# Filling the first areas of three passes by engine copies, and spreading one batch's comparisons

**Profiler page.** The page is one execution under the profiler, slowest core; times in us unless marked ns, Lnnn a source line. Parts: engine busy times, 40 slices in busy tenths (PEclk is TensorE's granted clock), DMA queues, the critical chain, the costliest instruction groups (busy, mean ns, idle before and its releaser), DMA issues.

```text
span 408.6 us, 13889 instructions; the slowest of 8 cores (401.6 to 408.6 us)
## 1 busy us (share of the span) xinstructions
PE 287.9 (70%) x5728; PEld 219.8 (54%) x5728; DVE 235.7 (58%) x830; ACT 127.7 (31%) x387; POOL 148.9 (36%) x294
## 2 busy tenths in 40 slices
PE   0022361476878794889959898428999999759995
PEld 0022261365856784779856787305666666416441
DVE  6997985799467884668353699351322242236101
ACT  0911401112445453566433657301111111102111
POOL 0672304474599655685365746121000000000000
PEclk9999856656988896899968999857888898956889
DMA  2387001523067501650068788819699999999940
GB/s 31 34 213 231 1 4 13 62 33 42 3 96 117 96 6 23 109 70 4 4 107 196 178 185 230 278 37 271 179 273 272 296 268 290 264 259 262 271 127 13
DMA packets 153348, 55.63 MB, mean 136 GB/s; under 512 B 103171, under 2 KB 138223, under 8 KB 153286
## 3 DMA queue, kind: packets, MB, share of 16 engines
q1 hardware_dynamic: 145574, 54.57, 54.4%
q10 hardware_dynamic: 7712, 0.19, 1.2%
HBM read 48.70 MB, written 0.26 MB: 120 GB/s over the span
## 4 chain that ended last, share of the span: by engine, by line
PE 52%; DVE 17%; issue 8%; POOL 7%; ACT 3%; DMA 2%; SPq 2%; POOLq 0%; DVEq 0%; ACTq 0%
PE ps_qk L1366 8%; PE ps_t L897 5%; PE ps_acc L1426 5%; PE ps_v L1386 4%; PE ps_acc L989 2%; PE ps_acc L1650 2%; DVE ring L1035 2%; DVE ring L1022 2%; PE ps_qk L1637 2%; PE ps_v L989 2%; DVE tie L1025 2%; POOL ring_vo L629 2%; SPq L649 2%; DVE pt L1121 1%; PE ps_qk L956 1%
## 5 line engine op out<-in xcount | busy, mean ns | idle before, releaser
L757 POOL TENSOR_TENSOR pn<-e,oz 128x480 f32<-128x480 f32 x44 | 45.0, 1023 | 3.4
L744 POOL TENSOR_TENSOR e<-fs,mx 128x160 f32<-128x160 f32 x44 | 21.0, 476 | 48.9 <-DVE mx L1106 48.9
L1121 DVE STREAM_TRANSPOSE pt<-pn 128x512 f32<-128x512 f32 x44 | 30.9, 703 | 9.0 <-POOL pn L757 7.6
L817 ACT ACTIVATE e<-e 128x160 f32<-128x160 f32 x44 | 14.8, 336 | 61.2 <-POOL e L744 61.2
L1614 POOL MEMSET e_mhalf<- 64x1 f32 x1 | 0.1, 98 | 87.1 <-DVE x L1557 87.1
L1102 DVE TENSOR_REDUCE fs<-ps_qk 128x160 f32<-128x480 f32 x22 | 14.3, 652 | 21.4 <-PE ps_qk L956 21.3
L966 PE MATMUL ps_pt<-wc,ring 128*128 128x32 f16 (+1 forms) x352 | 25.0, 189 | 1.7 <-ACT ys L812 1.4
L966 PE MATMUL ps_o<-wc,ring 128*128 128x32 f16 (+1 forms) x352 | 25.2, 192 | 0.5 <-issue 0.5
L967 PE MATMUL ps_pt<-wc,ring 128*128 128x32 f16 (+1 forms) x352 | 25.0, 190 | 0.3 <-issue 0.3
L967 PE MATMUL ps_o<-wc,ring 128*128 128x32 f16 (+1 forms) x352 | 25.1, 192 | 0.0
L1366 PE MATMUL ps_qk<-ring,a_hT 128*64 128x256 f32 x192 | 24.3, 410 | 0.5 <-ACT a_hT L1482 0.5
(11 more groups left out here) (353 smaller groups left out, 791.0 us busy)
## 6 DMA issues: line engine op xcount, KB each, us to landing
ring<-L_attn_wkv SPq DMA_DIRECT2D x48, 256.0 KB, 5.6
ring<-L_ffn_ew SPq DMA_DIRECT2D x48, 256.0 KB, 6.2
ring<-L_attn_wq SPq DMA_DIRECT2D x24, 256.0 KB, 4.8
ring<-L_attn_wo SPq DMA_DIRECT2D x24, 256.0 KB, 6.3
ring<-ring_vo SPq DMA_DIRECT2D x40, 64.0 KB, 2.5
ring<-dif SPq DMA_DIRECT2D x40, 64.0 KB, 3.3
ring_qk<-L_attn_wq SPq DMA_DIRECT2D x8, 256.0 KB, 5.3
ring_qk<-L_attn_wkv SPq DMA_DIRECT2D x8, 256.0 KB, 3.8
```

The costliest lines, as they stand in the source:

```text
L744: pool.tensor_tensor(e[:, x % 3, :, :], fs[:, x % 2, :, :], mx[:, x % 2, :].unsqueeze(2).to_broadcast([P, GB, K]), ALU.subtract).then_inc( ...
L757: pool.tensor_tensor(pn[:, x % 2, :, 0:PB * K].rearrange("p u (i k) -> p u i k", i=PB), e[:, x % 3, :, :].unsqueeze(2).to_broadcast([P, GB ...
L1121: dve.transpose(pt[:, x % 2, :], pn[:, x % 2, :, :].rearrange("p u c -> p (u c)")).then_inc(S["pt_ready"], 1)
```

**Old kernel.**

| what | value |
|---|---|
| time, median of 3 (lowest, highest) | 404.05 us (403.9, 410.17) |
| profiled execution: own time | 410.32 us |
| profiled execution: span of the slowest core | 408.6 us |
| PE / DVE / ACT / POOL busy in the span | 70% / 58% / 31% / 36% |
| chain that ended last, by engine | PE 52%, DVE 17%, issue 8%, POOL 7%, ACT 3%, DMA 2%, SPq 2% |

**Computes.**

```python
inds_sorted = _sorted_indices(coords)                 # 4 orders: argsort of 4 space-filling keys
inds_list = [_window_inds(s) for s in inds_sorted]    # 10 neighbours along each order
def _get_graph_features(feats, inds_list, perm, W, b):
    neigh = gather(feats, inds)                       # per order: N x 10 x C
    gf = concatenate([center, neigh - center])        # the differences
    qh = x16.reshape(B * N, k, nheads, 32)            # 10 x 10 attention per point and head, in f16
    attn = softmax(einsum('bihd,bjhd->bhij', qh, qh) / sqrt(32))
    out = einsum('bhij,bjhd->bihd', attn, qh)
    return out @ W.T + b
g1 = _get_graph_features(f0, inds_list, perm1, W_lin1, b_lin1)
feats1 = lrelu(instance_norm(W_conv1 @ g1)).max(-1)
g2 = _get_graph_features(feats1, inds_list, perm2, W_lin2, b_lin2)
feats2 = lrelu(instance_norm(W_conv2 @ g2)).max(-1)
```

**Modification.** In the passes whose first chunk is 0, 6 and 9 (passes 0, 2 and 3), part 0 of the first area, for the first two steps, is written by copies: DVE takes heads 0 and 1, ACT heads 2 and 3. The four DMAs of that part are gone, and the scores of those steps wait for the copies. Differences 0 and 1 of chunk 0 go to DVE, 2 and 3 stay on POOL. Of batch 1's four comparisons one instead of two runs ahead of step 0, and the others follow one to a slot in slots 0 to 2, each with its `ties` on POOL; ranks and one-hots of batch 1 go from slots 2 and 3 to 4 and 5, the sort for pass 1 from slot 4 to slot 6, and the edges and differences of pass 1 to later slots.

```diff
-DVE_PIECES = {0: (1, 3), B * CHUNKS: (0, 1, 2, 3), (B + 1) * CHUNKS: (0, 1, 2, 3)}
+DVE_PIECES = {0: (0, 1), B * CHUNKS: (0, 1, 2, 3), (B + 1) * CHUNKS: (0, 1, 2, 3)}
+FILLED = (0, B * CHUNKS, (B + 1) * CHUNKS)
...
-    put("dve", 0, "compare", 1, 2)
-    put("dve", 0, "compare", 1, 3)
-    put("pe", 1, "count_ranks", 1)
-    put("dve", 2, "ranks", 1)
+    for i in range(1, NC):
+        put("dve", i - 1, "compare", 1, i)
+    for i in range(NC):
+        put("pool", i, "ties", 1, i)
+    put("pe", 3, "count_ranks", 1)
+    put("dve", 4, "ranks", 1)
     put("pe", 0, "transpose_input", 1)
     put("dve", 1, "split", 1)
     for c in range(METHODS):
-        put("dve", 2 + c // 2, "one_hot", 1, c)
-    sorts = (None, 4, first[2] - SORT, first[3] - SORT)
+        put("dve", 4 + c // 2, "one_hot", 1, c)
+    sorts = (None, 6, first[2] - SORT, first[3] - SORT)
...
         elif q == CHUNKS:
-            slots = (6, 6, 7, 7)
+            slots = (8, 8, 9, 9)
+        elif q == CHUNKS + 1:
+            slots = (10, 11, 11, 12)
+        elif q == CHUNKS + 2:
+            slots = (12, 13, 14)
...
+            if q in FILLED and i < PART:
+                put("act", s, "fill_area", q, i)
...
+    def fill(eng, copy, q, i, heads):
+        b = q // CHUNKS % B
+        if q >= AREAS:
+            eng.wait_ge(S["y_ready"], units(chunk_end(q - AREAS)))
+        if i == 0:
+            eng.wait_ge(S["edges_done"], q // CHUNKS + 1)
+        for h in heads:
+            rows = slice(32 * h, 32 * h + 32)
+            out, src = area[q % AREAS][rows, i * GB:(i + 1) * GB, h, :], dif[b][rows, i * GB:(i + 1) * GB, :]
+            last = copy(out, src)
+        return last
...
         def chunk(q, part):
+            if q in FILLED and part == 0:
+                return
...
+        def fill_area(q, i):
+            act.wait_ge(S["dve_dif_ready"], pieces_of(q, i, True))
+            fill(act, lambda out, src: act.activation(out, src, ACT.Copy), q, i, (2, 3)).then_inc(S["act_filled"], 1)
...
         ext_copy(0)
+        for i in range(PART):
+            fill_area(0, i)
...
-            pe.wait_ge(chunk_ready[q % AREAS][gi // PART], 16 * GH * (q // AREAS + 1))
+            if q in FILLED and gi < PART:
+                pe.wait_ge(S["dve_filled"], filled(q, gi))
+                pe.wait_ge(S["act_filled"], filled(q, gi))
+            else:
+                pe.wait_ge(chunk_ready[q % AREAS][gi // PART], 16 * GH * landed(q, gi // PART))
...
             difference(dve, q, i).then_inc(S["dve_dif_ready"], 1)
+            if q in FILLED and i < PART:
+                dve.wait_ge(S["dve_dif_ready"], pieces_of(q, i, True))
+                fill(dve, dve.tensor_copy, q, i, (0, 1)).then_inc(S["dve_filled"], 1)
...
-        for i in range(2):
-            compare(1, i)
+        compare(1, 0)
         for i in DVE_PIECES[0]:
             differences(0, i)
```

More of the change, by code:

```diff
@@ L429, in _, with filled, landed @@
             link.settle()
-DVE_PIECES = {0: (1, 3), B * CHUNKS: (0, 1, 2, 3), (B + 1) * CHUNKS: (0, 1, 2, 3)}
+DVE_PIECES = {0: (0, 1), B * CHUNKS: (0, 1, 2, 3), (B + 1) * CHUNKS: (0, 1, 2, 3)}
+FILLED = (0, B * CHUNKS, (B + 1) * CHUNKS)
+def filled(q, i):
+    return PART * FILLED.index(q) + i + 1
+def landed(q, part):
+    return sum(c % AREAS == q % AREAS and not (part == 0 and c in FILLED) for c in range(q + 1))
 def pieces(q):
@@ L512, in side_tasks @@
             put("dve" if i in DVE_PIECES.get(q, ()) else "pool", s, "differences", q, i)
-            if (q, i) == (1, 1):
-                put("pool", s, "ties", 1)
+            if q in FILLED and i < PART:
+                put("act", s, "fill_area", q, i)
     for p in range(PASSES):
@@ L591, in cross_attention @@
         "input_transposed", "split_ready", "sorted_in_psum", "sorted_copied", "sorted_t_in_psum", "ext_ready", "edges_written", "edges_done",
-        "dif_ready", "dve_dif_ready", "ctr16_ready",
+        "dif_ready", "dve_dif_ready", "dve_filled", "act_filled", "ctr16_ready",
         "s12_ready", "totals_ready", "var_ready", "rstd_ready", "norm_ready", "ctr1_in_psum", "ctr1_ready",
@@ L632, in difference @@
                                  ALU.subtract)
+    def fill(eng, copy, q, i, heads):
[9 more added lines that the diff above has]
+        return last
     def sync_program(sp):
         def chunk(q, part):
+            if q in FILLED and part == 0:
+                return
             first = q % CHUNKS * CHUNK
             lo, hi = part * PART, min(pieces(q), (part + 1) * PART)
-            if q % CHUNKS == part == 0:
+            if q % CHUNKS == 0 and part == (q in FILLED):
                 sp.wait_ge(S["edges_done"], q // CHUNKS + 1)
@@ L643, in chunk @@
             sp.wait_ge(S["dve_dif_ready"], pieces_of(q, hi - 1, True))
-            if q >= AREAS and part == 0:
+            if q >= AREAS and part == (q in FILLED):
                 sp.wait_ge(S["y_ready"], units(chunk_end(q - AREAS)))
@@ L699, in gpsimd_program, with ties @@
             pool.wait_ge(S["zero_ready"], h + 1)
[L701 to L707, removed]
+        def ties(b, i):
+            pool.wait_ge(S["compared"], NC * b + i + 1)
+            t = tie[:, i, :, :]
+            pool.affine_select(out=t, in_=t, compare_op=ALU.is_gt, fill=0.0, base=0, pattern=[[0, METHODS], [1, P]],
+                               channel_multiplier=-1).then_inc(S["ties_ready"], 1)
         def norms(p):
@@ L759, in expand @@
                                oz[:, x % 2, :, :].unsqueeze(3).to_broadcast([P, GB, PB, K]), ALU.mult).then_inc(S["probs_ready"], 1)
-        ties(0)
+        for i in range(NC):
+            ties(0, i)
         edges(0)
@@ L846, in scalar_program @@
             for task in AT["act"].get(s, ()):
-                {"sorted_copy": sorted_copy, "ext_copy": ext_copy, "ctr1_copy": ctr1_copy, "ctr16_copy": ctr16_copy}[task[0]](*task[1:])
+                {"fill_area": fill_area, "sorted_copy": sorted_copy, "ext_copy": ext_copy, "ctr1_copy": ctr1_copy, "ctr16_copy": ctr16_copy}[task[0]](*task[1:])
     def tensor_program(pe):
```

**Predicted.** The prediction took TensorE's wait for the first area to bound the openings and DVE to limit pass 0. Of 11 us at most, pass 0 netted nothing and 1.5 and 2 us survived: 404.05 - 3.5 = 400.5 us, range 395 to 405.5.

**After the run.** Run time went up by 2.2%.

The changed kernel took 415.94 us (median of 4, 413.62 to 423.29) against 407.08 us before in the same comparison: ratio 1.0215, 95% interval 1.0146 to 1.0284, slower by about 9 us. The prediction had 400.5 us and a small gain. One of the four, 423.29 us, ran with a lower TensorE clock on one die than on the other and is left out of the ratio.

The account below looks back on a forecast made before the run.

Parts of the forecast that it names:

- Each opening comes 3.5 to 4.4 us earlier: Openings filled by copies: pass 0 about 4.4 us earlier, passes 2 and 3 about 3.5 us each, 11 us at most.
- 1.2 estimated: First area at an opening: a fill by copies takes about 1.2 us after the edges, from a 0.60 us ACT copy.
- Pass 0 nets nothing: Pass 0: its 4.4 us earlier opening is taken back by DVE's moved comparison and the later sort; nothing net.
- The term of 3.0 us: Pass 0, behind the first fold: the comparison moved out of TensorE's shadow adds 3.0 us where DVE limits.
- The late slots of ranks, one-hots and sort: Pass 0: one-hots two steps later make sort, POOL edges and pass 1's opening store late; pass 1 may wait.
- strongest way to slower, 409 us: Pass 1 waits 5 us longer than pass 0 gained; blocked DVE and ACT cancel the other openings' gains: 409 us.
- 1.5 and 2 us of the fills in passes 2 and 3 survive: Openings of passes 2 and 3: of 3.5 us gained at each, 1.5 and 2 us remain.
- The hold on ACT and DVE: Before passes 2 and 3: fills delay DVE's fold and ACT's copies of the last step, leaving 1.5 and 2 us.
- both terms that were taken back: Pass 0's gain of 4.4 us falls to nothing net; passes 2 and 3 keep 1.5 and 2 of 3.5 us each.

**Why the prediction was wrong.**

The main cause of the outcome: inside pass 0 TensorE stands 14.6 us for batch 1's ties, on all 8 cores, where it stood 6.1 before. (A tie is the mask that POOL lays over a comparison for equal keys.) The count of batch 1's ranks stands in TensorE's own order in front of step 4, and it needs the last tie. The change put one comparison more behind the start of step 0, one to a slot, so that DVE ended the last one at 91.3 us (83.6 before); its tie, in POOL's slot 3 behind a softmax, ended at 93.8 (84.3 before). The second pass opened 5.5 us later although the first opened 4.9 earlier.

With the new slots and no fill the time was 1.0202 of before (1.0140 to 1.0265), against 1.0215 (1.0146 to 1.0284) for the whole change. With the whole change, but a second comparison ahead of step 0, TensorE still waited 11.5 us: the last comparison ended 6.8 us earlier, and its tie, left in slot 3, started 7.0 us after it. The second pass opened 2.0 us earlier than with the whole change, pass 3 lost that again, and the time stayed at 1.0214 (1.0151 to 1.0277). With the ties in POOL's slots 0 and 1 as well, the wait was 3.5 us and the time 1.0039 (1.0001 to 1.0076). So it takes both, the earlier comparison and the earlier ties. The early ties alone were not run; as the last tie of the changed kernel started 1.9 us after its comparison had ended, an estimate from these rows is that they alone save no more than about 2 us.

Point by point:

- *Each opening comes 3.5 to 4.4 us earlier.* This held. Pass 0 opened 4.9 us earlier. With the fills and the old slots it was 4.0; with the new slots and no fill pass 0 opened 1.3 us earlier too, so the comparison that left its place ahead of step 0 had a share. The gap to the first step of passes 2 and 3 fell from 8.0 and 7.5 us to 4.1 and 4.0. A fill took 1.26 us on ACT, 1.2 estimated; on DVE it took 2.05 us beside POOL and 0.58 alone, which the sum did not have.
- *Pass 0 nets nothing: the moved comparison costs 3.0 us on DVE, and the later sort delays pass 1.* This step failed: pass 0 netted -5.5 us, as 10.4 us were lost inside it. DVE was the limit, as the prediction said, but only up to the last comparison: it shows no idle time from 66.4 to 93.2 us, then idles 3.87 us. The term of 3.0 us was too small, since the moved comparison took 5.8 us beside POOL. Above all the sum had no wait of TensorE for the ties: the prediction did not look for what stands in TensorE's order in front of the next step. The late slots of ranks, one-hots and sort, which it feared, cost only 2.1 us (pass 1 opens at 118.0 with early comparison and ties, at 115.9 with the old slots). The prediction's strongest way to slower, 409 us, named a late pass 1, but by the wrong wait.
- *1.5 and 2 us of the fills in passes 2 and 3 survive.* This failed too: nothing survived. From the opening of pass 1 to the last step of pass 3 it took 130.4 us with no fill, 130.9 with passes 0 and 2 filled, 134.1 with all three. So the fill of pass 2 brought -0.5 us and that of pass 3 -3.2 us. Inside pass 2, from its first step to its last, 37.8 us became 41.5 with its fill; inside pass 3, 39.1 became 46.4. The hold on ACT and DVE was named, but not followed to what they feed. In the first step of pass 3 TensorE stood 2.83 us for ACT's copy of the step before, and DVE's late differences sent the next stores out late, with weight loads ahead of them in SyncE's one queue. With all four differences written ahead of DVE's fills, the steps of pass 3 from the third on took 28.0 us instead of 30.7 (27.6 before), while the first two gaps stayed long; the time did not show it. With the fill of pass 3 taken out the time was 1.0117 (1.0060 to 1.0175).
- *The whole.* The fills alone, in the old slots, made no measurable difference: 1.0029 (0.9989 to 1.0069). Pass 3 opened 7.0 us earlier than before and took 8.1 us longer to its last step.

The range of 395 to 405.5 us missed 415.94, since in the sum both terms that were taken back were bounded by the gain of the opening, as if a hold could at worst cancel it. Here the wait put into TensorE's order cost more than the wait that the fill removed.

**What to carry to other kernels.**

When work moves to later slots, follow each engine's own order from it: a task that TensorE runs between two steps, and that needs the last result of the moved work, stops every step behind it. A copy that replaces a DMA is paid for in what stands behind it on the copying engine; here that also sent later stores out late, behind bulk loads in a queue that issues in order. Spread work only up to the point at which its last piece is needed, and read that point from the consumer's order, not from the producer's load.

**What the runs showed of the hardware.**

In the rows of pass 0 a DVE copy or comparison that stood beside a long POOL operation took about as long as that operation. The fill's copy took 1.02 us while POOL wrote differences and 0.29 us alone (2.05 and 0.58 for two), in the opening of pass 0. The same is seen in the comparison moved behind step 0, on DVE and POOL:

```profile
71.99 3.09 POOL L647 TENSOR_TENSOR ring_vo<-ext,ctr 128x480 f16<-128x480 f32 x3
...
72.01 1.15 DVE L1065 TENSOR_SCALAR ring<-ring_qk,keycols 128x256 bf16<-128x256 f32 x1
73.08 1.11 DVE L1067 TENSOR_SCALAR ring<-ring_qk,keycols 128x256 bf16<-128x256 f32 x1
74.11 1.04 DVE L1068 TENSOR_SCALAR tie<-ring_qk,keycols 128x128 bf16<-128x128 f32 x1
75.08 0.34 DVE L1065 TENSOR_SCALAR ring<-ring_qk,keycols 128x256 bf16<-128x256 f32 x1
```

So that comparison took 5.8 us (70.7 to 76.5) where it had taken 3.0 ahead of step 0. The Trainium skill, page "SBUF — State Buffer", section "Who interferes with whom", says that copies, casts and tensor_scalar on DVE can take a pair of ports shared with GpSimd (POOL in the rows), that the one which issues first holds it for the whole instruction and the other blocks fully, and that PE and ACT wait on nobody. The trace agrees: three DVE operations of that comparison, some 0.3 us each alone, took 1.04 to 1.15 us beside three POOL operations of 1.03 us, and ACT's fill took 1.26 us beside POOL and without it.

ACT's copy of 32 partitions by 512 took 0.63 us, that of 128 by 512 ahead of pass 0 took 0.60 us: with a quarter of the partitions the copy was no shorter. The two differ in source and type too (f16 `dif` against f32 `ps_r`), so what the partitions alone do is not shown.

Attention ran at a granted clock of 0.83 to 0.87, by core, in the profiled execution of the kernel before (410.32 us) and 0.92 to 0.96 in that of the changed one, and took 90.5 to 92.8 us on the cores against 83.0 to 85.7. Most of the stage on the slowest core of each, before and changed (window, length, busy time of PE, PEld, DVE, ACT, POOL, PE clock, DMA share, GB/s):

```profile
273.30:364.00 90.70, 82.32 (x612) 52.49 (x612) 25.58 (x82) 13.26 (x33) 3.55 (x17) 0.84 0.91 261
```

```profile
280.90:366.00 85.10, 75.25 (x612) 49.62 (x612) 26.41 (x84) 13.61 (x34) 3.53 (x17) 0.92 0.89 255
```

So the two profiled spans (408.6 and 412.9 us) lie closer than the times: on these cores the graph part ended 7.6 us later and attention was 6.5 us shorter (85.7 against 92.2). The profiles of all six experiments had 0.90 to 0.96 there too, by core, those with and without the fill of pass 3 alike, so the clock does not follow from the change in that pass; what sets it stays open.
